# First low-rank merge in half matrices, and the Laplacian along s by partition-shifted copies

### Which function is being tuned?

```python
h = relu(x @ (wi + 2*common_b @ common_a + 2*expert_b[e] @ expert_a[e]).T)   # F = 512
y = x + h @ (wo + ...the same for the second layer...).T
lap_d = y[:, :, d-1] - 2*y + y[:, :, d+1]        # reflected at the ends
lap_s = y[:, s-1, :] - 2*y + y[:, s+1, :]        # reflected at the ends
out = y + zX*lap_d + zY*lap_s + zR*y*(1 - y)     # z per sample, all in float32
```

### Which lines change?

The first four w1 products are made in two halves of 256 columns each, left halves into banks 4 to 7 and right halves into banks 0 to 3; the other four follow whole as banks are read. For w1 number 6, TensorE also adds wi by a matmul with half the identity, and ScalarE copies it out with a factor of 2. One warm-up matmul of 7 is gone, as are the six between the first and the second merge. TensorE reads the expert numbers one per row.

For four-row units the Laplacian matmuls, y_hi and y_lo are gone. GpSimd issues four transfers a unit, which copy y within SBUF one partition up and one down (126 partitions of 2 KB each) and fill the two reflected ends; VectorE adds the two copies (far) and the finishing operation reads far, with -2*zY moved into the linear coefficient. Units of two rows and one keep the matmul. Unit 0 is taken up one row later.

```diff
-WARMUPS = 7
+WARMUPS = 6
...
-BEGIN = [rows.stop + 1 for rows in UNITS]
+BEGIN = [max(rows.stop + 1, LEAD + 2) for rows in UNITS]
...
-LAP_AT = {4: 2, 2: 1, 1: 0}
-
-Q_AHEAD = {4: {}, 2: {0: (0,)}, 1: {0: (0,)}}
-Q_BEHIND = {4: {0: (0, 1), 1: (2, 3)}, 2: {0: (1,)}, 1: {}}
-
-W1_ADDED = (0, 1, 2, 4, 5, 6)
-W1_SCALED = (3, 7)
+
+LAP_AT = {2: 1, 1: 0}
+SHIFTED = [u for u in range(NU) if SIZE[u] == GROUP]
+
+Q_AHEAD = {4: {0: (0,)}, 2: {0: (0,)}, 1: {0: (0,)}}
+Q_BEHIND = {4: {0: (1, 2), 1: (3,)}, 2: {0: (1,)}, 1: {}}
...
+        LEFT, RIGHT, WHOLE = slice(0, F // 2), slice(F // 2, F), slice(0, F)
+
+        def m1_bank(m, columns):
+
+            return bank[J + m] if columns == LEFT and m < J else bank[m]
...
+            for u in SHIFTED:
+                k, rows = u % 2, y[:, u % NB, 0:GROUP].rearrange("p j d -> p (j d)")
+                pool.wait_ge(y_done, u + 1)
+                if u >= 2:
+                    pool.wait_ge(far_done, u - 1)
+                up, down = (near[:, k, n].rearrange("p j d -> p (j d)") for n in range(2))
+                nc.gpsimd.dma_start(up[1:P - 1], rows[0:P - 2]).then_inc(near_in[k], 16)
+                nc.gpsimd.dma_start(down[1:P - 1], rows[2:P]).then_inc(near_in[k], 16)
+
+                for n, side_ in enumerate((up, down)):
+                    nc.gpsimd.dma_start(side_[0:P:P - 1], rows[1:P - 1:P - 3]).then_inc(near_in[k], 16)
...
-            scale_w1(0)
-            act.wait_ge(lap_made, 6)
-            nc.scalar.activation(lap_r[:], lap_t[:], ACT.Copy).then_inc(lap_rounded, 1)
+            scale_w1(3, LEFT, 4, w1_scaled)
+            scale_w1(3, RIGHT, 8, w1_scaled)
             act.wait_ge(ld_itok, 16)
             first_experts = [expert_of(1), expert_of(2)]
-            scale_w1(1)
+            scale_w1(7, LEFT, 10, w1_scaled)
+            scale_w1(7, RIGHT, 10, w1_scaled)
+            scale_w1(6, WHOLE, 12, w1_copied)
...
+            def add_w1(m, columns, m1_count):
+                dve.wait_ge(m1_ready, m1_count)
+                nc.vector.scalar_tensor_tensor(out=w1[:, m, columns], in0=m1_bank(m, columns)[:, columns],
+                                               scalar=ALPHA, in1=wi_sb[:, columns], op0=ALU.mult,
+                                               op1=ALU.add).then_inc(w1_added, 1)
+
             dve.wait_ge(ld_wi, 16)
-            for m in W1_ADDED:
-                if m == J:
-                    dve.wait_ge(ld_itok, 16)
-                    first_experts = [expert_of(0), expert_of(3)]
-                dve.wait_ge(m1_ready, m + 1)
-                nc.vector.scalar_tensor_tensor(out=w1[:, m], in0=bank[m][:, :], scalar=ALPHA, in1=wi_sb[:],
-                                               op0=ALU.mult, op1=ALU.add).then_inc(w1_added, 1)
-            dve.wait_ge(w1_added, len(W1_ADDED))
-            dve.wait_ge(w1_finished, len(W1_SCALED))
+            for m in range(3):
+                add_w1(m, LEFT, m + 1)
+            for m in range(3):
+                add_w1(m, RIGHT, J + m + 1)
+            dve.wait_ge(ld_itok, 16)
+            first_experts = [expert_of(0), expert_of(3)]
+            add_w1(4, WHOLE, 9)
+            add_w1(5, WHOLE, 11)
+            dve.wait_ge(w1_added, W1_ADDS)
+            dve.wait_ge(w1_finished, W1_SUMS)
+            dve.wait_ge(w1_copied, 1)
...
+                linear = lin_far if u in SHIFTED else lin
                 act.wait_ge(y_done, u + 1)
                 for n in rows:
                     b = UNITS[u].start + n
                     last = nc.scalar.activation(q[:, u % NB, n], y[:, u % NB, n], ACT.Identity,
-                                                bias=lin[:, b:b + 1], scale=neg_zr[:, b:b + 1])
+                                                bias=linear[:, b:b + 1], scale=neg_zr[:, b:b + 1])
...
-            def y_rest(u):
-                k, n = u % NB, SIZE[u]
-                dve.wait_ge(y_hi_done, split_units(u))
-                nc.vector.tensor_tensor(y_lo[:, k, 0:n], y[:, k, 0:n], y_hi[:, k, 0:n].bitcast(F32),
-                                        ALU.subtract).then_inc(y_lo_done, 1)
+            def add_near(u):
+                dve.wait_ge(near_in[u % 2], 64 * (u // 2 + 1))
+                nc.vector.tensor_tensor(far[:, u % 2], near[:, u % 2, 0], near[:, u % 2, 1],
+                                        ALU.add).then_inc(far_done, 1)
...
-                dve.wait_ge(lap_ready, u + 1)
+                if u in SHIFTED:
+                    dve.wait_ge(far_done, u + 1)
+                else:
+                    dve.wait_ge(lap_ready, u - len(SHIFTED) + 1)
                 dve.wait_ge(local_done, u + 1)
                 if u >= NR:
                     dve.wait_ge(stored[u % NR], 16 * (u // NR))
                 for n in range(SIZE[u]):
                     b = UNITS[u].start + n
-                    last = nc.vector.scalar_tensor_tensor(out=res[:, u % NR, n],
-                                                          in0=lap_bank[u % NO][:, n * D:(n + 1) * D],
+                    along_s = far[:, u % 2, n] if u in SHIFTED else lap_bank[u % NO][:, n * D:(n + 1) * D]
+                    last = nc.vector.scalar_tensor_tensor(out=res[:, u % NR, n], in0=along_s,
...
             for u in range(4):
                 add_x(u)
                 neighbours(u)
-                y_rest(u)
                 points(u)
                 local_terms(u)
+                add_near(u)
                 finish(u)
...
-            for q_ in range(Q):
-                pe.wait_ge(ld_b1[q_], 16)
-                for j in range(J):
-                    merge_w1(q_ * J + j)
-            for n in range(1, 4):
-                pe.wait_ge(w1_added, n)
-                keep_warm(2, bank[0])
+            pe.wait_ge(ld_b1[0], 16)
+            for columns in (LEFT, RIGHT):
+                for m in range(J):
+                    merge_w1(m, columns).then_inc(m1_ready, 1)
+            pe.wait_ge(ld_b1[1], 16)
+            pe.wait_ge(w1_added, 1)
+            merge_w1(4, WHOLE).then_inc(m1_ready, 1)
+            pe.wait_ge(w1_scaled, 1)
+            merge_w1(7, WHOLE).then_inc(m1_ready, 1)
+            pe.wait_ge(w1_added, 2)
+            merge_w1(5, WHOLE).then_inc(m1_ready, 1)
+            pe.wait_ge(w1_added, 3)
+            merge_w1(6, WHOLE)
+            pe.wait_ge(ld_wi, 16)
+            pe.wait_ge(eye_made, 2)
+            nc.tensor.matmul(bank[6][:, :], half_eye[:], wi_sb[:], start=False, stop=True).then_inc(m1_ready, 1)
 
             pe.wait_ge(ld_b2, 16)
             pe.wait_ge(ld_a2[0], 16)
-            pe.wait_ge(w1_scaled, 1)
+            pe.wait_ge(w1_added, 6)
+            pe.wait_ge(w1_scaled, 2)
...
-                else:
-                    pe.wait_ge(y_lo_done, split_units(u))
-                    nc.tensor.matmul(into, lap_r[:], y_hi[:, k, 0:SIZE[u]].rearrange("p j d -> p (j d)"),
-                                     start=True, stop=False)
-                    nc.tensor.matmul(into, lap_r[:], y_lo[:, k, 0:SIZE[u]].rearrange("p j d -> p (j d)"),
-                                     start=False, stop=True).then_inc(lap_ready, 1)
...
+            def next_expert():
+                if len(experts) < B:
+                    experts.append(expert_of(len(experts)))
+
             for t in range(B):
                 hidden_row(t)
-                if t in (2, 3):
-                    experts.append(expert_of(t - 2))
+                if t < LEAD:
+                    next_expert()
```

More of the change, by code:

```diff
@@ L43 @@
 NR = 4
-LAP_AT = {4: 2, 2: 1, 1: 0}
-Q_AHEAD = {4: {}, 2: {0: (0,)}, 1: {0: (0,)}}
-Q_BEHIND = {4: {0: (0, 1), 1: (2, 3)}, 2: {0: (1,)}, 1: {}}
-W1_ADDED = (0, 1, 2, 4, 5, 6)
-W1_SCALED = (3, 7)
+LAP_AT = {2: 1, 1: 0}
+SHIFTED = [u for u in range(NU) if SIZE[u] == GROUP]
+Q_AHEAD = {4: {0: (0,)}, 2: {0: (0,)}, 1: {0: (0,)}}
+Q_BEHIND = {4: {0: (1, 2), 1: (3,)}, 2: {0: (1,)}, 1: {}}
+W1_ADDS, W1_SUMS = 8, 4
 W2_ADDED = (0, 1, 2, 4, 5, 6)
@@ L75, in build @@
         lin_part = sb("lin_part", [P, B])
+        lin_far = sb("lin_far", [P, B])
         neg_zr = sb("neg_zr", [P, B])
         lap_t = sb("lap_t", [P, P])
-        eye = sb("eye", [P, P])
+        half_eye = sb("half_eye", [P, P])
         mix = sb("mix", [P, P])
@@ L82, in build @@
         side_mix = sb("side_mix", [P, P])
-        lap_r = sb("lap_r", [P, P], F32R)
         act_warm = sb("act_warm", [P, 1])
@@ L93, in build @@
         y = sb("y", [P, NB, GROUP, D])
-        y_hi = sb("y_hi", [P, NB, GROUP, D], F32R)
-        y_lo = sb("y_lo", [P, NB, GROUP, D], F32R)
+        near = sb("near", [P, 2, 2, GROUP, D])
+        far = sb("far", [P, 2, GROUP, D])
         q = sb("q", [P, NB, GROUP, D])
@@ L113, in build @@
         lap_made = sem("lap_made")
-        lap_rounded = sem("lap_rounded")
         eye_made = sem("eye_made")
@@ L121, in build @@
         w1_finished = sem("w1_finished")
+        w1_copied = sem("w1_copied")
         w2_added = sem("w2_added")
@@ L132, in build @@
         y_done = sem("y_done")
-        y_hi_done = sem("y_hi_done")
```

(71 more changed lines are left out.)

### Where does the old version spend its time?

The page is one execution under the profiler, slowest core; times in us unless marked ns, Lnnn a source line. Parts: engine busy times, 40 slices in busy tenths (PEclk is TensorE's granted clock), DMA queues, the critical chain, the costliest instruction groups (busy, mean ns, idle before and its releaser), DMA issues. The chain is left out here.

```text
span 79.6 us, 2108 instructions
## 1 busy us (share of the span) xinstructions
PE 74.8 (94%) x650; PEld 70.4 (89%) x650; DVE 48.9 (61%) x139; ACT 39.2 (49%) x77; POOL 7.2 (9%) x16
## 2 busy tenths in 40 slices
PE   4999979998989999999999999999999999999970
PEld 4955778998979999999999999999999999989950
DVE  0009993940282876379449736882999665788580
ACT  0606095640087239714971496359836464662500
POOL 5505650600000000000000000000000000000000
PEclk9999999999999999999999999999999999999999
DMA  1998849796785685567566954466383101010312
GB/s 20 329 275 260 325 176 357 279 319 234 256 324 224 222 309 222 227 219 272 207 247 206 349 224 183 158 238 259 138 263 135 71 21 45 16 58 0 99 33 66
DMA packets 9516, 15.64 MB, mean 197 GB/s; under 512 B 1187, under 2 KB 2467, under 8 KB 9507
## 3 DMA queue, kind: packets, MB, share of 16 engines
q1 hardware_dynamic: 9072, 15.08, 53.1%
q10 hardware_dynamic: 434, 0.44, 1.9%
HBM read 6.08 MB, written 2.10 MB: 103 GB/s over the span
## 5 line engine op out<-in xcount | busy, mean ns | idle before, releaser
L569 PE MATMUL bank<-xT,w_slot 128*128 128x128 f32 x256 | 33.9, 277 | 0.7 <-DVE w_slot L350 0.5
L576 PE MATMUL bank<-w,hT 128*128 x256 | 33.7, 276 | 0.2 <-ACT hT L330 0.2
L569 PEld LDWEIGHTS bank<-xT,w_slot 128*128 128x128 f32 x256 | 31.6, 192 | 2.0 <-issue 1.2
L576 PEld LDWEIGHTS bank<-w,hT 128*128 128x128 f32 x256 | 31.0, 192 | 0.6 <-issue 0.6
L330 ACT ACTIVATE hT<-bank 128x512 f32<-128x512 f32 x32 | 19.0, 594 | 15.1 <-PE bank L569 14.7
L315 ACT ACTIVATE q<-y,lin,neg_zr 128x128 f32<-128x128 f32 x31 | 14.0, 485 | 4.0 <-DVE y L398 4.0
L398 DVE TENSOR_TENSOR y<-bank,x_sb 128x512 f32<-128x512 f32 (+2 forms) x13 | 6.3, 486 | 10.1 <-PE bank L576 10.1
L419 DVE TENSOR_TENSOR point<-q,y 128x512 f32<-128x512 f32 (+2 forms) x12 | 6.0, 499 | 8.7 <-ACT q L315 8.6
L440 DVE SCALAR_TENSOR_TENSOR res<-bank,z_sb,local 128x128 f32<-128x128 f32 x31 | 9.0, 344 | 1.3 <-DVE local L427 0.5
L427 DVE SCALAR_TENSOR_TENSOR local<-side,z_sb,point 128x128 f32<-128x128 f32 x31 | 9.2, 346 | 0.8
L307 ACT ACTIVATE y_hi<-y 128x512 fp32r<-128x512 f32 x5 | 3.2, 631 | 9.2 <-DVE y L398 9.2
(11 more groups left out here) (40 smaller groups left out, 29.0 us busy)
## 6 DMA issues: line engine op xcount, KB each, us to landing
w_slot<-w SPq DMA_DIRECT2D x28, 256.0 KB, 2.4
xT<-in_xt SPq DMA_DIRECT2D x8, 256.0 KB, 3.9
x_sb<-in_xs SPq DMA_DIRECT2D x8, 256.0 KB, 3.2
out<-res SPq DMA_DIRECT2D x5, 256.0 KB, 2.7
a_sb<-in_a SPq DMA_DIRECT2D x2, 256.0 KB, 4.7
out<-res SPq DMA_DIRECT2D x4, 128.0 KB, 1.8
b_sb<-in_b SPq DMA_DIRECT2D x1, 256.0 KB, 3.1
b_sb<-in_b ACTq DMA_DIRECT2D x1, 256.0 KB, 4.0
```

The source lines that it names most:

```text
L569: last = nc.tensor.matmul(h_bank[b % 2][:, c * S:(c + 1) * S], w1_slot[:, b % NS, c * P:(c + 1) * P], xT[:, b], start=True, stop=True)
L576: last = nc.tensor.matmul(acc, hT[:, b % NH, c], w2[:, bass.ds(e, 1), c * D:(c + 1) * D].rearrange("p a d -> p (a d)"), start=(c == 0), st ...
```

### How long did it take before?

| | before |
|---|---|
| time, median of 3 | 81.61 us |
| the profiled execution's own time | 81.41 us |
| its span in the trace | 79.6 us |
| TensorE matmuls busy | 74.8 us, 94% |
| VectorE busy | 48.9 us, 61% |
| ScalarE busy | 39.2 us, 49% |
| GpSimd busy | 7.2 us, 9% |
| y of a four-row unit, VectorE (L398) | 0.69 us |
| y_lo, VectorE (L413), five of them | 0.687 us each |
| y_hi, ScalarE (L307), five of them | 0.631 us each |
| one finishing operation of one row, VectorE (L440) | 344 ns |
| w1 additions of VectorE (L359), six of them | 683 ns each |
| SyncE, issue of a 256 KB load (L201, at 27.12 us) | 0.47 us |
| DMA share, 24 to 34 us | 0.66 |

### What was predicted before the run?

TensorE was taken to bound the kernel from 16 us to the last row, the loads of b2 and the first w1 slot before. Winning 2.65 us gave 78.96 us; 0.35 us for small waits made 79.3 us, range 78.4 to 81.8.

### Did it help?

The kernel now needs 4.9% more time.

The kernel after takes 85.83 us (median of four, 85.29 to 86.74) against 81.57 us: a ratio of 1.049, interval 1.042 to 1.056. It is slower by about 4 us. All ratios here leave out slow runs, those over 1.5% above the fastest run of their kernel (here the one at 86.74 us), while the medians keep them.

The account below looks back on a forecast made before the run.

Parts of the forecast that it names:

- The start wins 0.4 us: Start of the rows: the first hidden row's 0.52 us wait for VectorE's slot goes, ScalarE's slot takes some back; 0.4 us won.
- The Laplacian pairs cost 0.45 us each: Rows: each of five Laplacian pairs costs TensorE 0.45 us, all on the path; 2.25 us won, 2.65 us with the start.
- The copies land in 3.8 to 4.3 us after y: VectorE's loop: issues of 0.35 to 0.47 us and a 2.4 us landing bring the shifted copies just in time.
- The sum of the copies stands in place of y_lo: VectorE's loop: it holds the neighbours' sum, 0.69 us, in place of y_lo.
- the reckoning of the 4.4 us: VectorE's loop: 7.16 us to the next unit, less 0.69 for its addition and 2.1 for sum and finishing operations.
- The traffic does not hurt: DMA: the copies add 0.5 MB a unit to engines two thirds busy, where slots run rows ahead.
- The way to be slower: Four units: GpSimd issues of 0.9 us make each unit 1.6 us late, TensorE stops; 4.6 us lost, about 83.5; slower 0.19.
- the slack of a row: TensorE in the slower case: stops only once this is gone; 1.8 us taken off 6.4 us over four units.

### Why was the prediction wrong?

79.3 us with a range of 78.4 to 81.8 was predicted, and 85.83 us measured. The main cause: VectorE's loop from one four-row unit to the next became longer than TensorE's four rows (8.12 to 9.49 us against 7.16 us), as it stands for the shifted copies and only then turns to the next unit's y. With VectorE's order changed so that it takes the copies in after the next y (the late order, below; the old order is that of the kernel after), and all transfers kept, the kernel took 80.33 us, 5.5 us less. The second cause is the presence of the transfers themselves: leaving them out, where nothing waited for them, gave 2.8 us in the old order (82.73 to 79.93 us), and 2.6 us in the late one (80.33 to 77.73 us).

The steps one by one:

- *The start wins 0.4 us.* It won 0.28 us at y of unit 0. The wait of the first hidden row for its slot did not go, it shrank from 0.52 to 0.35 us: the last w1 now comes by an identity matmul and a copy on ScalarE, and VectorE waited 0.92 us for that.
- *The Laplacian pairs cost 0.45 us each, so 2.65 us in all can be won.* The place was right, the size too small: with the transfers left out and their sum, which then adds y to itself, taken in late, the kernel took 77.73 us, 4.05 us under the kernel before. The four spacings of y went from 7.50, 7.62, 7.75 and 7.60 us to 6.45, 6.95, 7.20 and 7.14. The first of them held more than a pair before, among it a 0.42 us gap ahead of an output matmul at 23.5 us; which of the small changes there won how much was not taken apart. After y of the fifth unit, where one pair was left, 0.9 us were won.
- *The copies land in 3.8 to 4.3 us after y, just within the 4.4 us that the loop allows.* This step failed. They came 7.0, 5.4, 6.2, 6.1 and 6.1 us after y. GpSimd's four issues took 2.1 to 2.2 us instead of 1.4 to 1.9 and began 0.3 us after y, and the landing took 3.9 us (4.2 us for the small ones, issued last), priced at the 2.4 us of a slot copy in a kernel without these transfers. They land among four slot copies that SyncE issues in the same microseconds, and slow those as well. In place of copies just in time, VectorE waited 0.79 to 1.55 us for those of each unit. With the copies not waited for, in the old order, the kernel took 82.73 us: the wait is worth 3.1 us.
- *The sum of the copies stands in place of y_lo, so VectorE's loop is as it was.* This step failed too. The sum was counted by its duration and not by its place. y_lo ran in the idle time in which VectorE waits for q, ScalarE's linear factor; the sum runs behind that wait, behind the operation that reads q and behind the local terms, and the reckoning of the 4.4 us left all of these out. Without any transfer VectorE reached the sum 5.76 us after y of the first unit and 4.53 to 4.85 us after the next three. So y of unit 1 still came 8.22 us after unit 0, of which about 0.6 us go to a later q, and the next spacings were 7.10 to 7.32 us. This kernel took 79.93 us, against 77.73 us with the order changed: 2.2 us for the order alone, most of it at the first unit.
- *The traffic does not hurt, since slots are filled rows ahead.* True of the slots and wrong of the kernel, in the late order at least, where it was tested. TensorE reads an expert number from SBUF once a row, in the same queue as its matmuls, and this read has no lead. Among the transfers one took 1634 ns. In the late order, with the reads and the address arithmetic behind them left out and the transfers kept, the kernel took 77.25 us instead of 80.33 us.
- *The way to be slower: copies land after 6.0 us, ScalarE's q holds back the ReLU, TensorE stops, 83.5 us.* The end of this chain is what happened, at the chance of 0.19 given to it: ScalarE waited 4.25 us for the next y, and TensorE 2.43 us for the ReLU behind it. Its first link is not: an issue was to take 0.9 us and took 0.50 to 0.69 us, and the copies were late for their landing and VectorE for the place of the sum. That its spacing of 7.16 + 1.6 = 8.76 us is near the measured mean of 8.7 us is therefore in part luck. Its time came out 2.3 us low, mainly as it took off 1.8 us for the slack of a row: 78.96 us plus the whole 6.4 us would have been 85.4 us.

One way through the measured kernels leads to the 85.83 us: 77.73 us with the sum late and no transfers, 2.6 us more with the transfers (80.33), 2.4 us more with the sum back at its place ahead of the next y, but not waiting for the copies (82.73), 3.1 us more with the wait for the copies (85.83). The kernels were timed in three groups, in which the kernel before took 81.57, 81.48 and 81.78 us.

### What carries over to other kernels?

When a transfer replaces work on an engine, write the loop of the consumer as a chain from one unit's start to the next, with the transfer's issues and its landing among today's traffic, and compare it with the time of the bottleneck; if it doesn't fit, take the result in one unit later, which here needed no further buffer. An operation that moves behind a wait adds its whole duration to the loop, even if it replaces one just as long that ran during the wait; it costs time wherever the loop has no room left. Small reads into registers on the bottleneck engine have to be counted among those who suffer from new traffic, for they sit in its queue with no lead: here, in the late order, leaving them and their address arithmetic out gave 3.1 us.

### What did the runs show of the hardware?

A register read from SBUF by TensorE's queue took 296 ns at least and 306 to 310 ns in the median without GpSimd's transfers, the longest 572 to 789 ns. With them the median was 309 to 464 ns and the longest 1152 to 1634 ns in four kernels; SyncE's own reads, 261 to 481 ns before, reached 1997 ns in the late order. The Trainium skill, page "DMA: Bandwidth & Descriptors", section "Latency and other measured facts", gives a floor of about 600 ns for a `tensor_load`. The traces here are at half of that, 296 ns at least, and the measurement decides.

Transfers of 252 KB from GpSimd, beside slot copies and loads, took 3.9 us to land in the median, with 0.54 to 0.69 us of issue each on GpSimd. The Trainium skill, page "DMA: Bandwidth & Descriptors", section "Anatomy of one DMA — SWDGE (gpsimd) path", puts a transfer from GpSimd at 2.0 us plus its bytes at 436 GB/s, which would be an estimate of 2.6 us; the trace is 1.3 us above it.

After the 2.43 us stop of TensorE in the kernel after, the granted clock fell from 1.0 (2.4 GHz) to 0.5 (1.2 GHz) for 3.4 us. In stretches of one microsecond (columns: stretch and its length, busy us of TensorE's matmuls, its weight loads, VectorE, ScalarE and GpSimd with their instructions, clock, DMA share, GB/s):

```profile
31.00:32.00 1.00, 0.00 (x0) 0.00 (x0) 0.96 (x2) 0.59 (x2) 0.33 (x1) 1.00 0.35 133
32.00:33.00 1.00, 0.47 (x2) 0.48 (x3) 0.18 (x2) 1.00 (x3) 1.00 (x3) 0.66 0.60 182
33.00:34.00 1.00, 1.00 (x7) 1.00 (x7) 0.00 (x0) 1.00 (x3) 0.75 (x2) 0.50 0.91 246
34.00:35.00 1.00, 1.00 (x6) 1.00 (x6) 0.84 (x2) 0.02 (x1) 0.00 (x0) 0.50 1.06 361
35.00:36.00 1.00, 1.00 (x8) 1.00 (x7) 0.99 (x4) 0.00 (x0) 0.00 (x0) 0.64 1.02 275
```

It is not a main cause: of the four runs of this kernel, three had a mean clock of 0.98 and took 85.61 to 86.74 us, and the one at 1.0 took 85.29 us. With the two small transfers of each unit left out, two runs at 0.98 took 83.96 and 84.90 us and two at 1.0 took 84.89 and 84.90 us. That VectorE's loop hid the slower TensorE would explain it, but was not tested.
